# A perceiver block on eight cores: where x, table and query weights are loaded, how row maxima are laid out, and how score steps take banks

## The edit

`x`, `table` and `wq` are loaded from ScalarE's queue. VectorE no longer takes `wv_hi`; ScalarE does. The transposes of x and the projection of the queries are items of a new order, behind the first keys. A maxima item is now one chunk of one half: four matmuls of 32 rows each into the banks 2 to 5, and one reduction over the four. Two rounds of the old form (`R`, chunk 3 of the second half) are left for the score stage. Score steps and these rounds take three pairs of banks in turn, with four buffers of probabilities and three of sums. The sums of step s are added two steps later, `combine_up` and the output projection use bank 6 and wait for the first half's finished sums.

```diff
--- before.py
+++ after.py
...
 STEPS = [(c, k) for c in range(DC) for k in range(NK)]
-ROUNDS = [[("M", c, n, r) for n in range(NCH) for r in range(2)] for c in range(DC)]
-
-
...
-PR = 3
+NS = len(STEPS)
+FRONT = [("K", 0, 0), ("K", 1, 0), ("X",), ("K", 0, 1), ("Q",), ("K", 1, 1), ("K", 0, 2), ("M", 0, 0), ("K", 1, 2), ("K", 0, 3),
+         ("M", 0, 1), ("K", 1, 3), ("V", 0), ("M", 0, 2), ("V", 1), ("V", 2), ("M", 0, 3), ("V", 3), ("V", 4), ("V", 5),
+         ("SHIFT", 0), ("V", 6), ("M", 1, 0), ("V", 7), ("V", 8), ("M", 1, 1), ("V", 9), ("V", 10), ("V", 11),
+         ("M", 1, 2), ("V", 12)]
+
+BATCHES = [[("S", 2 * b), ("S", 2 * b + 1)] + ([("R", b)] if b < 2 else [("SHIFT", 1)] if b == 2 else []) for b in range(NS // 2)]
+KV_ITEMS = [i for i in FRONT if i[0] == "K" or (i[0] == "V" and i[1] % 2 == 0)]
+M_FRONT = [i for i in FRONT if i[0] in ("M", "SHIFT")]
+M_ITEMS = M_FRONT + [i for b in BATCHES for i in b if i[0] in ("R", "SHIFT")]
+SLOT_ITEMS = [i for b in BATCHES for i in b if i[0] in ("S", "R")]
+M_COUNT = [sum(i[0] == "M" and i[1] == 0 for i in M_ITEMS), sum(i[0] != "SHIFT" for i in M_ITEMS)]
+PR, PS = 4, 3
 def perceiver(nc, io):
...
         kv_ring = [bank[0], bank[6], bank[7], bank[1]]
         turn_x_ps, q_ps = bank[2], bank[3]
         o_ps = bank[6:8]
-        out_ps, comb_ps = bank[4], bank[5]
+        out_ps = comb_ps = bank[6]
         x_loaded, x_again_loaded, const_loaded, late_loaded = (
...
         def kv_bank(item):
             return kv_ring[KV_ITEMS.index(item) % 4]
-
...
+        def taken_by(i):
+
+            n_shift = sum(x[0] == "SHIFT" for x in M_ITEMS[:i + 1])
+            return i + 1 - n_shift, n_shift
+
+        def slot(item):
+            at = 2 * (SLOT_ITEMS.index(item) % 3)
+            return at, at + 2
         def raw_chunk(n):
             return raw[:, DC * CUT[n]:DC * CUT[n + 1]].rearrange("p (c t) -> p c t", c=DC)
         def s_banks(s):
-            return bank[2 * (s % 2):2 * (s % 2) + 2]
+            a, b = slot(("S", s))
+            return bank[a:b]
         block = ctx.enter_context(nc.Block())
...
             sp.dma_start(flat(wk), io["wk"]).then_inc(wk_loaded, 16)
             load_context(0)
-            sp.dma_start(const[:, 0:C_ROPE], io["table"]).then_inc(const_loaded, 16)
-            sp.dma_start(x_in[0:NQ, :], io["x"]).then_inc(x_loaded, 16)
             load_context(1)
-            sp.dma_start(flat(wq), io["wq"]).then_inc(wq_loaded, 16)
             load_context(2)
             load_context(3)
             sp.dma_start(flat(wv), io["wv"]).then_inc(wv_loaded, 16)
...
                 if t % 2 or t == NT - 1:
                     ins.then_inc(v_full, 1)
-            def m_taken_until(i):
+            def banks_taken(item):
+
+                i = M_ITEMS.index(item) - 1
                 if i >= 0:
-                    n_shift = sum(x[0] == "SHIFT" for x in M_ITEMS[:i + 1])
+                    n, n_shift = taken_by(i)
                     if M_ITEMS[i][0] == "SHIFT":
                         pe.wait_ge(shift_ready, n_shift)
                     else:
-                        pe.wait_ge(m_taken, i + 1 - n_shift)
-
-            def max_scores(c, n, r):
-
-                item = ("M", c, n, r)
-                if n == 0 and r == 0:
+                        pe.wait_ge(m_taken, n)
+
+            def slot_taken(item):
+                i = SLOT_ITEMS.index(item) - 3
+                if i < 0:
+                    if i == -3:
+                        pe.wait_ge(v_ready, NK - 2)
+                    else:
+                        pe.wait_ge(m_taken, taken_by(len(M_FRONT) - 1)[0])
+                elif SLOT_ITEMS[i][0] == "S":
+                    pe.wait_ge(p_ready, 2 * SLOT_ITEMS[i][1] + 2)
+                else:
+                    pe.wait_ge(m_taken, taken_by(M_ITEMS.index(SLOT_ITEMS[i]))[0])
+
+            def max_scores(c, n):
+
+                if n == 0:
                     pe.wait_ge(qb_ready[c], 1)
-                if M_ITEMS.index(item) == 0:
-                    pe.wait_ge(xt_ready, 1)
-                    pe.wait_ge(qlo_ready, DC)
-                m_taken_until(m_before[M_ITEMS.index(item)])
+                    if c == 0:
+                        pe.wait_ge(xt_ready, 1)
+                        pe.wait_ge(qlo_ready, DC)
+                banks_taken(("M", c, n))
                 pe.wait_ge(khi_ready[c][n], 1)
                 at = cols(n)
+                for p in range(PAIRS):
+                    rr = slice(32 * p, 32 * p + 32)
+                    ins = pe.matmul(bank[2 + p][:, 0:at.stop - at.start],
+                                    qb_hi[rr, c, 2 * (p % 2):2 * (p % 2) + 2].rearrange("p h q -> p (h q)"),
+                                    k_hi[rr, c, at], start=True, stop=True)
+                ins.then_inc(m_full, 1)
+
+            def late_max_scores(r):
+
+                slot_taken(("R", r))
+                pe.wait_ge(khi_ready[1][NCH - 1], 1)
+                at, a = cols(NCH - 1), slot(("R", r))[0]
                 for w in range(2):
                     half = slice(w * NQ, (w + 1) * NQ)
-                    ins = pe.matmul(m_banks(item)[:, w, 0:at.stop - at.start],
-                                    qb_hi[half, c, 2 * r:2 * r + 2].rearrange("p h q -> p (h q)"), k_hi[half, c, at],
+                    ins = pe.matmul(bank[a + w][:, 0:at.stop - at.start],
+                                    qb_hi[half, 1, 2 * r:2 * r + 2].rearrange("p h q -> p (h q)"), k_hi[half, 1, at],
                                     start=True, stop=True)
                 ins.then_inc(m_full, 1)
             def turn_maxima(c):
-                m_taken_until(m_before[M_ITEMS.index(("SHIFT", c))])
+                if c == 0:
+                    banks_taken(("SHIFT", 0))
                 pe.wait_ge(negmax_ready, c + 1)
-                pe.transpose(m_banks(("SHIFT", c))[:, 0, 0:P], neg_max[:, c, :], ident).then_inc(m_full, 1)
+                pe.transpose((bank[2], bank[7])[c][:, 0:P], neg_max[:, c, :], ident).then_inc(m_full, 1)
             def score(s):
...
                         pe.wait_ge(ones_ready, 1)
                     for n in range(NCH):
                         pe.wait_ge(klo_ready[c][n], 1)
-                if s >= 2:
-                    pe.wait_ge(p_ready, 2 * (s - 1))
+                slot_taken(("S", s))
                 halves = [slice(w * NQ, (w + 1) * NQ) for w in range(2)]
                 n = len(tiles(k))
                 r = rows(tiles(k)[0])
...
                 r = rows(tiles(k)[0])
                 if both:
                     pe.wait_ge(psum_ready, n + 2)
+                else:
+                    pe.wait_ge(p_ready, 2 * s + 2)
                 for p in range(PAIRS):
-                    src = p_sum[n // 2 % 2][p // 2] if both else probs[s % PR][p // 2][:, 0]
+                    src = p_sum[n // 2 % PS][p // 2] if both else probs[s % PR][p // 2][:, 0]
                     ins = pe.matmul(o_ps[c][32 * p:32 * p + 32, P:2 * P], ones_f[0:r], src[0:r, p % 2 * P:(p % 2 + 1) * P],
                                     start=False, stop=not both, skip_group_check=True)
-                if both:
-                    ins.then_inc(sums_done, 1)
-                else:
-                    ins.then_inc(o_full, 1)
+                ins.then_inc(sums_done if both else o_full, 1)
             def project_bias():
                 pe.wait_ge(bias_ready, 1)
-                pe.wait_ge(shift_ready, DC)
+                pe.wait_ge(comb_taken, DC)
                 for i, part in enumerate((bv_wo_hi, bv_wo_lo)):
                     pe.matmul(out_ps[:, 0:DM + 1], ones[:], part[:], start=(i == 0), stop=True, skip_group_check=True)
...
             def combine_up():
                 pe.wait_ge(down_loaded, 16)
                 pe.wait_ge(up_loaded, 16)
-                pe.wait_ge(m_taken, sum(len(r) for r in ROUNDS))
+                pe.wait_ge(o_ready, 1)
                 for c in range(DC):
                     ins = pe.matmul(comb_ps[:, c * P:(c + 1) * P], down_t[:, c * P:(c + 1) * P],
                                     up[:].rearrange("p h n -> p (h n)"), start=True, stop=True)
                 ins.then_inc(comb_full, 1)
-            for item in ORDER:
+            for item in FRONT:
                 if item[0] == "K":
                     project_k(*item[1:])
-                    if item == ("K", 1, 0):
-                        turn_x()
-                    elif item == ("K", 0, 1):
-                        project_q()
+                elif item[0] == "X":
+                    turn_x()
+                elif item[0] == "Q":
+                    project_q()
                 elif item[0] == "M":
                     max_scores(*item[1:])
                 elif item[0] == "V":
                     project_v(*item[1:])
...
+                else:
+                    turn_maxima(0)
+            ahead = [i for b in BATCHES for i in b]
+
+            def issue_score():
+
+                while ahead:
+                    item = ahead.pop(0)
```

(145 more changed lines are left out.)

## What the kernel has to compute

```python
# x [8,64,256], ctx_1024 [8,1601,256]; 16 heads of 16
def _L0_xattn_ref(q, k, v, Wq, bq, Wk, bk, Wv, bv, Wo, bo):
    qh = _split_heads(q @ Wq + bq)
    kh = _split_heads(k @ Wk + bk)
    vh = _split_heads(v @ Wv + bv)
    scores = jnp.einsum('bhsd,bhtd->bhst', qh, kh) / np.sqrt(D_K)
    attn = jax.nn.softmax(scores, axis=-1)
    out = jnp.einsum('bhst,bhtd->bhsd', attn, vh)
    return out.transpose(0, 2, 1, 3).reshape(B, S, D_MODEL) @ Wo + bo
...
x = x + _L0_xattn_ref(_layernorm(x, axis=-1), ctx_1024, ctx_1024, ...)
x = x + _L0_attn_ref(_layernorm(x, axis=-1), ...)   # one latent and one local attention layer, 64 tokens
x = x + _L0_ffn_ref(_layernorm(x, axis=-1), ...)    # one expert of 8 for each token
```

## Where the time went without the edit

| | |
|---|---|
| median of 3 runs | 104.32 us (104.11 to 104.53) |
| the profiled execution | 104.2 us, span 102.4 us on the slowest core (101.1 to 102.4) |
| TensorE busy | 89.2 us (87%) |
| VectorE, ScalarE, GpSimd busy | 54.6, 38.1, 30.7 us |
| the chain that ended last | PE 70%, DVE 10%, DMA 6%, ACT 5%, issue 4% |

### Its profile

How to read it: one execution, slowest core, us unless ns; L and a number is a source line. 1 busy time by engine, 2 the same in 40 slices (tenths; PEclk the granted TensorE clock), 3 DMA queues, 4 the chain that set the end, 5 groups by cost and what they waited for, 6 DMA issues and landing times.

```text
span 102.4 us, 2222 instructions; the slowest of 8 cores (101.1 to 102.4 us)
## 1 busy us (share of the span) xinstructions
PE 89.2 (87%) x904; PEld 60.4 (59%) x904; DVE 54.6 (53%) x118; ACT 38.1 (37%) x88; POOL 30.7 (30%) x50
## 2 busy tenths in 40 slices
PE   5990299999999799899499999998798999999980
PEld 2280289577777686777287788773254545534530
DVE  0450665778965556535499999504552136115820
ACT  5203536523322223664424754550374135413210
POOL 6000002199700000377355574970030041003000
PEclk9999556999999999999999999999999999999999
DMA  1979999998400000000000000000000000000001
GB/s 54 219 165 314 289 279 247 255 285 266 179 6 0 0 0 0 0 6 0 0 6 3 6 0 3 10 0 0 0 6 0 0 0 0 6 0 0 0 0 26
DMA packets 3114, 6.74 MB, mean 66 GB/s; under 512 B 344, under 2 KB 1824, under 8 KB 2976
## 3 DMA queue, kind: packets, MB, share of 16 engines
q1 hardware_dynamic: 3104, 6.60, 23.0%
HBM read 6.53 MB, written 0.07 MB: 64 GB/s over the span
## 4 chain that ended last, share of the span: by engine, by line
PE 70%; DVE 10%; DMA 6%; ACT 5%; issue 4%; SPq 2%; DVEq 0%
PE banks L449 10%; PE banks L507 8%; PE banks L521 7%; PE banks L435 7%; DMA raw<-ctx_dram 6%; PE banks L475 5%; PE banks L503 5%; PE banks L393 4%; PE banks L689 4%; PE banks L535 3%; DVE maxima L869 2%; PE banks L672 2%; PE banks L661 2%; PE banks L410 2%; PE banks L625 2%
## 5 line engine op out<-in xcount | busy, mean ns | idle before, releaser
L373 POOL TENSOR_TENSOR p_sum<-probs 128x256 f32<-128x256 f32 x24 | 17.5, 756 | 24.0 <-ACT probs L767 18.3
L869 DVE TENSOR_REDUCE maxima<-banks 128x2 f32<-128x896 f32 (+2 forms) x16 | 15.8, 990 | 9.6 <-PE banks L475 9.5
L767 ACT ACTIVATE probs<-banks 128x512 f32<-128x512 f32 (+1 forms) x28 | 14.2, 564 | 14.2 <-PE banks L507 14.2
L393 PE MATMUL banks<-ident_b 128*128 128x512 bf16 x41 | 11.7, 381 | 0.0
L521 PE MATMUL banks<-probs,v 128*32 128x128 f32 (+1 forms) x208 | 8.6, 279 | 0.3 <-ACT probs L767 0.3
L862 DVE SCALAR_TENSOR_TENSOR k_lo<-banks,const,k_hi 128x448 fp32r<-128x448 f32 (+2 forms) x8 | 5.1, 632 | 6.9 <-ACT k_hi L730 6.9
L449 PE MATMUL banks<-wv_hi,ctx_hi 128*128 128x256 f32 (+1 forms) x26 | 8.2, 315 | 0.0
L736 ACT ACTIVATE v<-banks 128x512 f32<-128x512 f32 (+1 forms) x7 | 4.0, 566 | 10.5 <-PE banks L449 10.5
L507 PE MATMUL banks<-qb_hi,k_lo 64*128 64x256 f32 (+1 forms) x52 | 7.4, 276 | 0.0
L507 PE MATMUL banks<-qb_hi,k_hi 64*128 64x256 f32 (+1 forms) x52 | 7.4, 276 | 0.0
L507 PE MATMUL banks<-qb_lo,k_hi 64*128 64x256 f32 (+1 forms) x52 | 7.4, 275 | 0.0
(11 more groups left out here) (173 smaller groups left out, 160.8 us busy)
## 6 DMA issues: line engine op xcount, KB each, us to landing
ew<-expert_w_dram SPq DMA_DIRECT2D x1, 2048.0 KB, 15.2
raw<-ctx_dram SPq DMA_DIRECT2D x2, 448.0 KB, 7.6
raw<-ctx_dram SPq DMA_DIRECT2D x1, 450.0 KB, 9.3
lqkv<-l_wqkv_dram SPq DMA_DIRECT2D x1, 384.0 KB, 10.5
wk<-wk_dram SPq DMA_DIRECT2D x1, 256.0 KB, 2.9
raw<-ctx_dram SPq DMA_DIRECT2D x1, 256.0 KB, 3.3
wq<-wq_dram SPq DMA_DIRECT2D x1, 256.0 KB, 6.8
wv<-wv_dram SPq DMA_DIRECT2D x1, 256.0 KB, 9.4
```

What stands on the lines that cost most here:

```text
L373: pool.tensor_tensor(p_sum[n // 2 % 2][w][:], at[:, 0], at[:, 1], ALU.add).then_inc(psum_ready, 1)
L393: pe.matmul(idle, what[:], what[:].unsqueeze(1).to_broadcast([P, 4, P]), start=True, stop=True)
L767: act.activation(probs[s % PR][w][0:r, 0:n].rearrange("p t m -> p (t m)"), s_banks(s)[w][0:r, 0:n * 2 * P], ACT.Exp, scale=DH ** -0.5).the ...
L869: dve.tensor_reduce(maxima[:, c, :, r, n], m_banks(("M", c, n, r))[:, :, 0:at.stop - at.start], AX.X, ALU.max).then_inc(m_taken, 1)
```

## Timing with the edit

The kernel now needs 3.6% less time.

The changed kernel takes 100.69 us (median of 4 runs, 100.33 to 100.90) against 104.30 us; the ratio is 0.9642, 95% interval 0.9607 to 0.9677, or 3.6 us less.

What follows compares the result with a forecast made beforehand. TensorE was taken to set the time through projections and scores, apart from an early gap and two maxima waits. 1.0 + 2.1 - 1.0 + 1.4 - 0.5 = 3.0 us off 104.32, and a little more: 101.0 us, 8 in 10 between 99.0 and 102.8.

Steps and rivals of the forecast that it cites:

- The early gap: Before the key projections: with x and table early, TensorE starts near 10.5 us instead of 12.06, winning 1.0 us.
- The clock: In the early stretch of key projections: the granted clock of 0.52 is probably not lifted; no separate term.
- The maxima: TensorE's row maxima matmuls: sixteen rounds become seven four-row-group items and two late rounds, 3.5 us instead of 5.6, 2.1 won.
- The 1.0 us given back to the long reductions: Over the projections: an item behind two value tiles waits for the previous four-bank reduction, a loss of 1.0 us.
- The second transpose: Score stage: two score steps between the second maxima's last reduction and their transpose remove a wait, 1.4 us won.
- What the score stage gives back: Score stage: the latent product waits for the first half's finished sums in a shared bank, a loss of 0.5 us.
- The slower outcome of 105.5 us: Early transfers hold chunks 0 and 1 back over 2 us and four row groups run one after another; slower overall 0.04.

## Afterwards

### Why the prediction was right

The forecast was 101.0 us (99.0 to 102.8) and faster; 100.69 us was measured, ratio 0.9642 (0.9607 to 0.9677). The main cause is that TensorE spends less on the row maxima: its matmuls for them were busy for 4.1 us in place of 6.8, and it waited 1.3 us for their reductions in place of 2.1 (slowest cores). With matmuls of 64 rows in place of 32 the changed kernel took 1.4 us more, about 1.1 of it in the stages that hold maxima, and with the second transpose straight behind the last maxima 1.8 us more. The second cause is that x's scale no longer waits behind the split of chunk 1, worth 1.4 us (0.7 to 2.0) alone on the kernel before. About 1 us was given back where the latent product waits. These effects were measured one at a time and don't add up exactly, as each moves the slowest core's clock and waits too.

**The early gap: right place, wrong means, too small.** The prediction put the start of TensorE near 10.5 us and won 1.0 us, from x and table being loaded early, with the query weights holding chunk 1 back. It came at 9.94 us in the mean of the cores, against 11.84 before, and the stage behind ended 1.9 us earlier. Chunk 1 was held back by 0.3 us and not by most of a microsecond: its split began at 8.93 us in the mean, against 8.67. The load queue brought none of the gain: with the three loads back on SyncE's queue the kernel took 100.49 us, ratio 0.9629, with the start at 9.75 us. The old profile told this already, in the end of x's statistics and the start of its scale (slowest core):

```profile
6.86 0.17 DVE L835 BATCH_NORM_AGGREGATE mv<-stats 64x2 f32<-64x6 f32 x1
...
10.13 0.28 ACT L711 ACTIVATE x_log<-mv,const 64x1 f32<-64x1 f32 x1
```

The statistics were done at 7.03 us, while the scale waited on ScalarE behind the split of chunk 1 until 10.13 us. Moving the scale ahead of that split, and the normalised x ahead of the first low part of the keys, took the kernel before to a ratio of 0.9868 with nothing else changed.

**The clock: right on six cores of eight.** The prediction left the low clock as it was. Before, it fell on all eight cores behind the early gap. After, it fell on six, on one of them only briefly (that stage took 11.96 us), and on two cores it stayed at 1.00; one of these did the key projections in 11.29 us, where a core with the fall took 13.33 us. The slowest core sets the time, so those two cores gave nothing. The Trainium skill ("TensorE: Matmul & The Clock Gate", Part 1) says that "the default state is throttled, and activity releases the throttle"; the traces agree: with the gaps filled by seven matmuls on the warm tile the granted clock stayed at 1.00 in that stage on all cores of the profiled execution, which took 98.69 us, and the ratio fell to 0.9451. In two of the four executions of that form one core still had the lower mean clock (0.966 and 0.959), and they took 100.94 and 101.03 us.

**The maxima: right, with two slips in size that offset each other.** An item, four matmuls of 32 rows, was put at 0.5 us and measured 0.40 to 0.43 us for 448 columns, as much as one pair of 64 rows before, and 0.32 us for 256. But seven items at 0.5 us are 3.5 us alone: the two late rounds, 0.22 us each, were left out of the sum, and with them the forecast saving was 1.7 us and not 2.1. TensorE's busy time in these matmuls fell by 2.7 us, from 6.8 to 4.1. With 64 rows in each of the four matmuls an item takes 0.60 us, and the kernel 1.4 us more (ratio 0.9773); in the profiled executions 0.5 us of the difference is a later start, which the row count does not explain. The Trainium skill ("TensorEngine Tiling (Array Packing)", Key Properties) states that different tiles can load weights and compute in parallel; the trace agrees: four matmuls of 32 rows take no longer than two of 64, and four of 64 rows take 0.60 us. The 1.0 us given back to the long reductions is about right as a count of waits (1.2 to 1.8 us, by core) less what stood there before (0.6 us). Its place is only in part as foreseen: the reduction of four banks takes 2.04 us, and TensorE waits 0.5 us at one item behind two value tiles, but up to 0.8 us at items with less work ahead of them, and not at all at the later items of the second half. The Trainium skill ("TensorEngine Tiling (Array Packing)", PSUM Bottleneck) warns that tiling speeds up TensorE but not the emptying of PSUM, and the trace agrees: the maxima reductions' share of the chain went from 2% to 6%. In all, the value stage went from 15.62 to 13.87 us, 1.75 us where 1.1 was forecast for all maxima.

**The second transpose: right.** The wait of 1.4 us was forecast to vanish, and it did. With the transpose put back straight behind the last maxima the wait came back at 1.4 us and the ratio rose from 0.9642 to 0.981, or 1.8 us. On six cores the score stage grew by 1.6 us with no change of the clock; on the other two the clock fell behind the wait and it grew by 3.1 us.

**What the score stage gives back: under-sized.** The sum had 0.5 us for the latent product, which shares a bank with the first half's sums. TensorE waited 1.0 us there, and with the product one step later the score stage shortened by 1.2 us. Another part was left out: between the last full step's weighing and the second output projection the new order takes 4.04 us (64.69 to 68.73), the old one 3.66 us (68.04 to 72.28, less 0.58 for the output projection that stood there). This 0.4 us is read from the traces alone; no run took it back. So the score stage shortened by only 0.3 us where 0.9 was forecast.

The stage totals miss with different signs: 0.9 us too little in the key stage (part of it is that two maxima items stand there where three rounds stood), 0.6 us too little in the value stage, 0.6 us too much in the score stage. That is 4.0 us in the mean of the cores and 3.6 us on the slowest, against 3.0 us in the sum. That the time was met to 0.3 us is in part luck: the misses offset each other. The slower outcome of 105.5 us, which was named without a sum behind it, did not come near: the chunks were held back by under 1 us and the four row groups run together.

### What to carry to other kernels

When TensorE waits for a small chain on other engines, read first at which instruction of their queues each link stands; here moving the scale ahead of a large copy did what a second load queue was meant to do. Pack small contractions into as many row groups as there are, but count the time that the reduction behind the shared banks takes, and place the next use far enough behind it: an item behind two value tiles still waited 0.5 us for the reduction of four full banks, and one behind three did not wait. If a product moves into a bank that another result must leave, give that result a whole step to leave it. After such a change compare all cores, not only the slowest, since the gain can stop at the core whose clock fell.

### What the runs showed of the hardware that was not expected

- The same program had its clock fall on some cores and not on others: in the changed kernel on six of eight, in the form with 64 rows, the same up to the key projections, on three of eight. The length of the gaps does not settle it: in that form TensorE had gaps of 0.4, 0.5 and 0.7 us ahead of the first 448-column key matmul on a core whose clock then fell, and of 1.3, 0.5 and 0.6 us on one where it did not. A core with the fall took up to 2.0 us longer for the key projections (13.33 against 11.29 us).
- A single wait of 1.4 us in the score stage was followed by a clock of 0.50 for about 3 us on two cores and left the others at 1.00; the score stage took 34.4 us on those two and 32.9 us on the others with the same wait.
- Seven added matmuls made the kernel faster in two executions of four (98.47 and 98.69 us; ratio 0.9451, against 0.9642); in the other two, at 100.94 and 101.03 us, one core had the lower mean clock and the gain was gone.
